# A projection kernel whose opening is reordered: loads on one queue, earlier root, first chunk scaled by ScalarE, weights awaited block by block

## The diff under test

All loads of `project` go out from SyncE, in the order of need: chunk 0, ones, condition, bias, modulation weights, the three weight blocks, chunk 1; before, GpSimd issued the chunks, the constants and the modulation weights, and SyncE the weight blocks. A later chunk's load is issued from SyncE too, ahead of the stores of the chunk two before it, and the loop of stores is unrolled. TensorE awaits `ones` alone for the sum of squares, and the other constants after it. ScalarE takes the root of chunk 0 before the weights' rounding copies, and each copy awaits only its own block. The first chunk's g and b are applied by ScalarE (four Identity activations with scale and bias) in place of VectorE's `tensor_scalar`s, between the copies of the second and third weight blocks. TensorE awaits the split of a weight block only ahead of the first tile that uses it.

```diff
--- before.py
+++ after.py
@@ -72,7 +72,9 @@
         mod_ps = rig.ps("mod_ps", [P, B, 4, KT])
 
         consts_in = rig.sem("consts_in")
-        weights_in = rig.sem("weights_in")
+        ones_loaded = rig.sem("ones_loaded")
+        weights_in = [rig.sem(f"weights_in{j}") for j in range(3)]
+        scaled = rig.sem("scaled")
         weight_hi = rig.sem("weight_hi")
         weights_split = rig.sem("weights_split")
         mod_sums = rig.sem("mod_sums")
@@ -97,28 +99,11 @@
             @block.gpsimd
             def _(pool):
 
-                def load_x(c, par):
-                    pool.dma_start(xc[:, par, :, :], xT[:, c, :, :].rearrange("k p t -> p k t")
-                                   ).then_inc(x_in[par], 16)
-
-                load_x(0, 0)
-                pool.dma_start(ones[:, :], ones_in[:, :]).then_inc(consts_in, 16)
-                pool.dma_start(cond[:, :], cT[:, :]).then_inc(consts_in, 16)
-                pool.dma_start(bias[:, :, :, :], mod_bias[:, :, :, :]).then_inc(consts_in, 16)
-                pool.dma_start(mod_w[:, :, :], modT[:, :, :]).then_inc(consts_in, 16)
-                load_x(1, 1)
-
                 for j in range(3):
                     pool.wait_ge(weight_hi, j + 1)
                     pool.tensor_tensor(w_part[:, 1, j, :, :], w_raw[:, j, :, :],
                                        w_part[:, 0, j, :, :].bitcast(F32), ALU.subtract
                                        ).then_inc(weights_split, 1)
-                with pool.Fori(1, CHUNKS // 2) as it:
-                    for par in range(2):
-                        c = it * 2 + par
-                        pool.wait_ge(h_ready, c - 1)
-                        load_x(c, par)
-
             @block.sync
             def _(sp):
 
@@ -127,21 +112,38 @@
                     sp.sem_inc(qk_stored[s], 32)
                 for s in range(VSLOTS):
                     sp.sem_inc(v_stored[s], 16)
+                def load_x(c, par):
+                    sp.dma_start(xc[:, par, :, :], xT[:, c, :, :].rearrange("k p t -> p k t")
+                                 ).then_inc(x_in[par], 16)
+
+                load_x(0, 0)
+                sp.dma_start(ones[:, :], ones_in[:, :]).then_inc(ones_loaded, 16)
+                sp.dma_start(cond[:, :], cT[:, :]).then_inc(consts_in, 16)
+                sp.dma_start(bias[:, :, :, :], mod_bias[:, :, :, :]).then_inc(consts_in, 16)
+                sp.dma_start(mod_w[:, :, :], modT[:, :, :]).then_inc(consts_in, 16)
                 for j in range(3):
                     sp.dma_start(w_raw[:, j, :, :], wT[j].rearrange("(k p) n -> p k n", p=P)
-                                 ).then_inc(weights_in, 16)
-                with sp.Fori(0, CHUNKS) as c:
+                                 ).then_inc(weights_in[j], 16)
+                load_x(1, 1)
+
+                def store(c):
                     for k in range(TILES):
                         sp.wait_ge(tile_free, c * TILES + BANKS + k + 1)
                         if k < QK:
-                            for part in range(2):
-                                sp.dma_start(qk_scr[k % 2, part, k // 2, c // CPB, c % CPB, :, :],
-                                             out_qk[:, k % SLOTS, part, :]
+                            for half in range(2):
+                                sp.dma_start(qk_scr[k % 2, half, k // 2, c // CPB, c % CPB, :, :],
+                                             out_qk[:, k % SLOTS, half, :]
                                              ).then_inc(qk_stored[k % SLOTS], 16)
                         else:
                             j = k - QK
                             sp.dma_start(v_scr[c // CPB, c % CPB * (CH // P) + j, :, :], out_v[:, j % VSLOTS, :]
                                          ).then_inc(v_stored[j % VSLOTS], 16)
+
+                for c in range(CHUNKS):
+                    if c + 2 < CHUNKS:
+                        sp.wait_ge(h_ready, c + 1)
+                        load_x(c + 2, c % 2)
+                    store(c)
                 for s in range(SLOTS):
                     sp.wait_ge(qk_stored[s], 32 * (QK // SLOTS) * CHUNKS + 32)
                 for s in range(VSLOTS):
@@ -181,14 +183,25 @@
                     if norm_next:
                         norm_hi(c + 1, 1 - par)
 
+                def weights_hi(j):
+                    act.wait_ge(weights_in[j], 16)
+                    act.activation(w_part[:, 0, j, :, :], w_raw[:, j, :, :], ACT.Copy
+                                   ).then_inc(weight_hi, 1)
+
                 act.wait_ge(x_in[0], 16)
                 act.activation(sq[:, :, :], xc[:, 0, :, :], ACT.Square).then_inc(sq_ready, 1)
-                act.wait_ge(weights_in, 48)
-                for j in range(3):
-                    act.activation(w_part[:, 0, j, :, :], w_raw[:, j, :, :], ACT.Copy
-                                   ).then_inc(weight_hi, 1)
                 root(0)
-                norm_hi(0, 0)
+                for j in range(2):
+                    weights_hi(j)
+                act.wait_ge(mod_ready, 1)
+                act.wait_ge(norm_step, NORM)
+                for k in range(KT):
+                    act.activation(xc[:, 0, k, :], xc[:, 0, k, :], ACT.Identity,
+                                   scale=mod[:, 0, 0, k:k + 1], bias=mod[:, 0, 1, k:k + 1]
+                                   ).then_inc(scaled, 1)
+                act.wait_ge(scaled, KT)
+                act.activation(h[:, 0, 0, :, :], xc[:, 0, :, :], ACT.Copy).then_inc(h_hi, 1)
+                weights_hi(2)
                 with act.Fori(0, CHUNKS // 2 - 1) as it:
                     chunk(it * 2, 0, it * 16 + 16, True)
                     chunk(it * 2 + 1, 1, it * 16 + 32, True)
@@ -223,7 +236,8 @@
                         dve.wait_ge(mod_sums, 1)
                         dve.tensor_tensor(mod[:, :, :, :], mod_ps[:, :, :, :], bias[:, :, :, :],
                                           ALU.add).then_inc(mod_ready, 1)
-                        dve.wait_ge(mod_ready, 1)
+                        dve.sem_inc(norm_step, NORM - 2)
+                        return
                     dve.tensor_scalar(gb[:, :, :], mod[:, c // CPB, 0:2, :], 1.0, None, ALU.mult
                                       ).then_inc(norm_step, 1)
                     dve.wait_ge(norm_step, done + 3)
@@ -282,6 +296,8 @@
                     pe.wait_ge(h_ready, c + 1)
                     for k in range(TILES):
                         pe.wait_ge(tile_free, c * TILES + k + 1)
+                        if k < 2 or k == QK:
+                            pe.wait_ge(weights_split, min(k, 2) + 1)
                         n = 0
                         for kt in range(KT):
                             for stat, mov in PASSES:
@@ -300,14 +316,14 @@
                         if norm_next and k == 1:
                             sum_squares(c + 1, False)
 
-                pe.wait_ge(consts_in, 64)
+                pe.wait_ge(ones_loaded, 16)
                 sum_squares(0, True)
+                pe.wait_ge(consts_in, 48)
                 for v in range(4):
                     for kt in range(KT):
                         mm = pe.matmul(mod_ps[:, :, v, kt], mod_w[:, v, kt * P:(kt + 1) * P],
                                        cond[:, :], start=True, stop=True)
                 mm.then_inc(mod_sums, 1)
-                pe.wait_ge(weights_split, 3)
                 with pe.Fori(0, CHUNKS // 2 - 1) as it:
                     chunk(it * 2, 0, True)
                     chunk(it * 2 + 1, 1, True)
```

## The program it belongs to

```python
def _tc_rmsnorm(x, t, gw, gb, bw, bb):
    g = (t @ gw.T + gb)[:, None, :]
    b = (t @ bw.T + bb)[:, None, :]
    inv_rms = jax.lax.rsqrt(jnp.mean(x * x, axis=-1, keepdims=True) + EPS)
    return g * x * inv_rms + b

x1 = x + _attention(_tc_rmsnorm(x, t, g1w, g1b, b1w, b1b), Wq, Wk, Wv, Wo)   # 16 heads of 32
out = x + x1 + _swiglu(_tc_rmsnorm(x1, t, g2w, g2b, b2w, b2b), gate_w, hid_w, out_w)
```

## Where the time went without the edit

| | us |
|---|---|
| median of 3 runs | 3319.98 (3318.2 to 3321.37) |
| the profiled execution | 3314.82, its span 3313.1 |
| PE busy | 3152.1 (95% of the span) |
| DVE busy | 1991.5 (60%) |
| ACT busy | 1421.9 (43%) |
| POOL busy | 1620.2 (49%) |

### Profiler output for the unedited kernel

How to read it: one execution, slowest core, us unless ns; L and a number is a source line. 1 busy time by engine, 2 the same in 40 slices (tenths; PEclk the granted TensorE clock), 3 DMA queues, 4 the chain that set the end, 5 groups by cost and what they waited for, 6 DMA issues and landing times. The chain is left out here.

```text
span 3313.1 us, 38607 instructions
## 1 busy us (share of the span) xinstructions
PE 3152.1 (95%) x14960; PEld 2020.4 (61%) x14960; DVE 1991.5 (60%) x1796; ACT 1421.9 (43%) x2501; POOL 1620.2 (49%) x540
## 2 busy tenths in 40 slices
PE   5999699999999999999999997699999998999999
PEld 4777255455555555555554552478888876888887
DVE  4554678878778788787887871653333347333332
ACT  2221066666666666666666665321111124111111
POOL 2000188888888888888888887312111202212110
PEclk9999599999999999999999998799999999999999
DMA  4444468787777777877878756311000030101001
GB/s 155 176 169 161 103 130 172 155 169 164 163 166 162 166 165 160 167 162 165 170 159 166 145 121 134 134 39 39 20 19 19 32 140 19 39 20 38 19 0 51
DMA packets 120945, 376.87 MB, mean 114 GB/s; under 512 B 11328, under 2 KB 28496, under 8 KB 94048
## 3 DMA queue, kind: packets, MB, share of 16 engines
q0 software_dynamic: 30064, 210.86, 30.7%
q1 hardware_dynamic: 90736, 164.02, 17.1%
HBM read 114.53 MB, written 58.72 MB: 52 GB/s over the span
## 5 line engine op out<-in xcount | busy, mean ns | idle before, releaser
L546 DVE TENSOR_REDUCE p_part<-p_smax 128x1 f32<-128x1024 f32 x1024 | 1185.4, 1217 | 261.8 <-PE p_smax L636 256.9
L532 ACT ACTIVATE p_prob<-p_sT 128x512 f32<-128x512 f32 x2048 | 1081.3, 599 | 580.9 <-PE p_sT L623 567.7
L489 POOL TENSOR_TENSOR p_pair_sum<-p_prob 128x2048 f32<-128x2048 f32 x192 | 882.3, 4595 | 132.0 <-ACT p_prob L532 103.8
L636 PE MATMUL p_smax<-p_kbuf,p_qbuf 96*128 96x512 f32 x2048 | 740.2, 444 | 36.9 <-DMA p_ones<-in_ones 29.8
L1073 PE MATMUL p_bank<-p_h,p_w_part 128*128 128x512 f32 x3072 | 720.0, 390 | 0.0
L623 PE MATMUL p_sT<-p_qbuf,p_kbuf 97*128 97x512 f32 x2048 | 667.0, 403 | 5.0 <-ACT p_prob L532 3.6
L1073 PEld LDWEIGHTS p_bank<-p_h,p_w_part 128*128 128x128 f32 x3072 | 576.6, 188 | 125.8
L636 PEld LDWEIGHTS p_smax<-p_kbuf,p_qbuf 96*128 96x128 f32 x2048 | 331.3, 193 | 408.2 <-DVE p_part L546 281.3
L656 PE MATMUL p_o_ps<-p_prob,p_vbuf 128*32 128x512 f32 x4096 | 493.6, 600 | 0.0
L623 PEld LDWEIGHTS p_sT<-p_qbuf,p_kbuf 97*128 97x128 f32 x2048 | 385.5, 189 | 165.5 <-ACT p_prob L532 85.7
L991 DVE TENSOR_TENSOR p_act_sb<-p_bank,p_act_sb 128x512 f32<-128x512 f32 x128 | 88.5, 692 | 559.9 <-ACT p_act_sb L902 559.9
(11 more groups left out here) (77 smaller groups left out, 1469.9 us busy)
## 6 DMA issues: line engine op xcount, KB each, us to landing
p_total<-p_pair_sum POOLq DMA_DIRECT2D x192, 1024.0 KB, 7.1
qk_scr<-p_out_qk SPq DMA_DIRECT2D x128, 256.0 KB, 2.2
p_kbuf<-qk_scr SPq DMA_DIRECT2D x96, 256.0 KB, 7.7
p_qbuf<-qk_scr SPq DMA_DIRECT2D x96, 256.0 KB, 7.5
p_scratch<-in_w_blocks SPq DMA_DIRECT2D x16, 1536.0 KB, 6.1
p_xc<-in_xT POOLq DMA_DIRECT2D x8, 1024.0 KB, 9.0
v_scr<-p_out_v SPq DMA_DIRECT2D x32, 256.0 KB, 2.3
p_vbuf<-v_scr SPq DMA_DIRECT2D x32, 256.0 KB, 8.3
```

Source lines behind the costliest of these rows:

```text
L489: pool.tensor_tensor(out, prob[:, at, :, :], prob[:, at + 1, :, :], ALU.add).then_inc(pair_added, 1)
L532: act.activation(prob[:, i % TILES, h, :], sT[:, s_bank(n), :], ACT.Exp, scale=SCALE).then_inc(exp_done, 1)
L546: dve.tensor_reduce(part[:, k // 2, k % 2:k % 2 + 1], smax[:, slot, :, :], AX_XY, ALU.max).then_inc(smax_free, 1)
L636: mm = pe.matmul(smax[:, slot, half, :], qbuf[0:ROWS, c % 4, h, q * P:(q + 1) * P], kbuf[0:ROWS, c // CPB % 2, h, kc * CH:(kc + 1) * CH], ...
```

## On the chip

New time over old: 0.9947, so faster.

| | before | after |
|---|---|---|
| median of 6 runs, us | 3319.27 (3314.74 to 3322.40) | 3301.50 (3300.01 to 3303.42) |
| profiled execution, us (its span) | 3314.82 (3313.1) | 3303.42 (3301.6) |
| first projection matmul starts, us | 44.39 | 29.81 |
| the next block's first instruction starts (POOL memset), us | 330.92 | 313.84 |
| that block's first matmul starts, us | 357.30 | 341.59 |

The ratio of the times is 0.9947, 95% interval 0.9934 to 0.9960: faster by 17.8 us (13 to 22). The change acts in the projection, and there the two traces differ by 17.08 us (330.92 - 313.84): 14.58 before the first projection matmul, 2.50 behind it. The hand-over to the next block (from its first instruction to its first matmul), which the change doesn't touch, took 26.38 us before and 27.75 after, and the profiled pair ends only 11.5 us apart.

The account below looks back on a forecast made before the run. The prediction took the first projection matmul's start as the bound, since TensorE hardly idles after it. Its sum was 3319.98 - 18.4 (earlier start) - 1 (sums of squares) = about 3300.6 us, range 3295 to 3308.

Parts of the forecast that it names:

- The bound: First projection matmul: TensorE waits 19.93 us for its start at 44.39, then hardly idles; gain is that start's shift, plus little.
- The three waits: Before the first projection matmul: chunk 0's square starting at 11.76, the root waiting until 27.36, VectorE's 4.24 us copy; all fall.
- The term that was mis-sized: Start of the first projection matmul: about 26 us in place of 44.39, saving 18.4.
- the chunk's arrival: Opening load: chunk 0, alone at the head of a queue, is in at about 6; square at 6.1, before 11.76.
- the scaling: First chunk on ScalarE, from about 19.1: four activations of 0.60 us take 2.4.
- the step that failed: VectorE behind the root of chunk 0: reciprocal and product take 5.84 us, from 12.7 to 18.5.
- The small term: Behind the start: later chunk loads go out behind v stores, giving back about 1 of 5.2 us of sums' cost.
- The other side: Projection: loads on the store queue come late, 4 us of TensorE for each of six chunks, ending about 3326; slower 0.02.

## Looking back

### Why the prediction was right

The forecast was 3300.6 us, in 3295 to 3308, faster; measured was 3301.5, a ratio of 0.9947. The main cause of the gain is the earlier start of the first projection matmul: 44.39 us before, 29.81 after, 14.58 of the 17.8 between the medians.

**The bound.** The prediction said that TensorE hardly idles once the projection has begun, so that the change is worth the shift of that start, plus little. It held: the next block began 17.08 us earlier, 14.58 by the start and 2.50 between the start and the projection's end.

**The three waits.** It named three: chunk 0 behind shared loads, the root of its mean square behind ScalarE's rounding copies of the weights, and VectorE's scaling (by g and b, the modulation) behind GpSimd's subtractions, which give the weights' low parts. Each is real. With one undone at a time in the changed kernel, the first matmul starts at 38.29 (root behind all three copies), 34.70 (loads issued as before) and 32.99 (scaling on VectorE) in place of 29.81, that is 8.48, 4.89 and 3.18 later. These add up to 16.55, more than the 14.58, so they don't simply add; where the chain meets GpSimd's subtractions differs from kernel to kernel. The root's early place alone, put into the kernel before, moved the first matmul by 0.96 us (43.43) and not the time (3321.15 against 3321.23 us, one execution each), since VectorE's scaling then ran into GpSimd's subtractions: four `tensor_scalar`s took 10.22 us in place of 1.91, and ended with the last subtraction at 37.83 plus 1.2. So the root's place is the largest of the three, but only where the scaling doesn't have to wait for GpSimd.

A fourth part was not undone by itself: TensorE awaits each weight block ahead of its first use. With the order chosen for ScalarE, the third block's subtraction ends at 33.99 in the changed kernel (29.12 + 4.87), so a wait for all three blocks would have held the first matmul to about 34.0, some 4.2 us later (an estimate from these rows). In this order the early scaling pays only together with the wait by blocks.

**The term that was mis-sized.** The prediction put the start at about 26 us, a saving of 18.4; it was 29.81, a saving of 14.58. Of the 3.8 missing, 0.75 is the chunk's arrival (the square at 6.85, not 6.1), and 0.53 the scaling: four activations took 2.93, not 2.4. It took the price from the root's activation, which has one constant scale and bias and reads the sums in PSUM, the memory that TensorE writes; the same form as the new one stood in the trace of before, further on, at 0.80 us:

```profile
L889 ACT ACTIVATE p_scratch<-p_scratch,p_gb x16: 797/801/818, 2146.7 to 2798.6; 128x512 f32<-128x512 f32 x16
```

The rest, 2.5 us (3.27 at the start of the scaling, less the 0.75 of the arrival), is the step that failed: VectorE's reciprocal of the root and its product with the chunk were taken at the 5.84 us that they and the modulation's addition took before. The product took 5.25 us in place of 2.29, because GpSimd's first subtraction, 15.56 to 20.07, was in progress when it was due at 16.98. With that subtraction held back until behind the product, the product took 2.29 and the scaling began at 19.55, when the modulation was ready. The same wait had been recognised in the eight-element copy of 4.24 us and was overlooked for the product, which in the kernel before had come due just as one subtraction ended and the next began: there the third subtraction took 6.54 us against 4.5 of the first two, so GpSimd had waited. The Trainium skill's page "SBUF — State Buffer" says, in "Who interferes with whom", that a VectorE instruction with two SBUF inputs contends with a GpSimd instruction that reads SBUF, that the shared ports are an exclusive lock, and that the order of issue decides who blocks. The traces agree: in each of the four kernels with that collision the blocked product, 2.29 us long by itself, ended about 2.15 us after the subtraction that it met, the first in three of them, the third in the other.

**The small term.** About 1 us was expected behind the start, from the v stores no longer meeting the chunk loads; it was 2.50. The waits of VectorE's copies of v for those stores went from 25.9 us to none, and TensorE's waits for the sums beyond the first from 5.2 to 3.8. But with the chunk loads issued from GpSimd as before, the rest of the projection took 284.08 us, as with the change (284.03; 286.53 before), and those sums cost 3.8, though copies of v waited 12.7 us for stores. So the reason given isn't borne out: the loads' new place is not needed for the gain.

Of the 2.50, about 1.25 is the pace of the first 24 matmuls (7.12 us in place of 8.37) and 1.4 the waits for the sums. The pace is TensorE's clock. The first matmuls last 628 ns and the later ones 393 to 398, and 628 is also what they last where the trace shows a granted clock of 0.50, 1.2 of 2.4 GHz (in the kernel with GpSimd held back, behind a wait of 3.09 us). TensorE had stood idle for 19.93 us before and 10.26 after; the trace's record of the clock begins, at full, only at 49.97 and 32.63, which is 5.6 and 2.8 us behind the first matmul. The prediction had no term for this. With one of the three waits put back the 24 matmuls took 7.46 to 7.75, so it isn't shown that all of the 1.25 belongs to the change.

What brings the 1.4 is not settled. The changed kernel and the three with one wait put back took 284.0 to 284.3 us behind the first matmul, the kernel before and the one with the root alone moved 286.5 and 287.4. The first four have the unrolled loop of stores and the other two don't, but that loop was not tried by itself.

**The other side.** The way to be slower, chunk loads that come late behind stores at 4 us for each (a price that no row gave), didn't occur. The load of chunk 3 goes out at 67.53 us; 76.58 before, less the 14.58 of the head, would be 62.0, so it is some 5.5 later against the matmuls. The square that needs it starts at 92.83, right behind the activation ahead of it, and ScalarE waits for no chunk's load after the first.

That a forecast with a term off by 3.8 us still came within 0.9 us of the median is partly luck: 1.5 us more came behind the start, 0.7 from a median before that was lower with six runs (3319.27) than with the three it reckoned from (3319.98), and 0.7 from the medians lying further apart than the traces' 17.08. The spread between executions (7.7 us before, 3.4 after) is as wide as these terms.

### What to carry to other kernels

In a head in which one chain sets the first matmul, follow the chain through every engine: moving one operation ahead is worth nothing if its successor meets the same busy neighbour (the root alone: 9.3 us earlier, 0.96 at TensorE). Where VectorE and GpSimd both work from SBUF, price each VectorE operation at the time when it will run in the new order, not at the duration in the old one; an operation that looked free may have come due in a gap. And a wait between the two that is pushed away from one place can turn up at the next: with GpSimd held back the first matmul started 2.8 us earlier, and the projection ended 1.9 later than with the change, because the new wait stood between matmuls and TensorE's granted clock was at half for 3.4 us behind it.

### What the runs showed of the hardware that was not expected

A GpSimd subtraction in progress held up VectorE's product of 128x2048 (5.25 us, 2.29 alone), its addition of 128x1024 (3.75 us, 1.22 alone), its scaling of 128x512 and even a copy of eight elements for each partition (4.25 us, 0.17 alone); and VectorE's product in progress stretched the subtraction behind it to 6.5 us, from 4.5. ScalarE's copies and activations in the same stretch kept their times (1.91 and 0.80 us). Not all of VectorE's work was held up: its reciprocal of 128x512 took 3.35 us with a GpSimd subtraction in progress throughout (22.19 to 25.54, with the root put behind the copies), the same as without, and additions with one input in PSUM kept their 0.18 us (128x32) and 0.69 us (128x512).

TensorE's clock fell to half (granted 0.50 from 37.95 to 41.35 us) behind a wait of 3.09 us in the middle of the projection, in the kernel with GpSimd held back; the waits of 0.56 us at the same place in the changed kernel left it at full.

The hand-over to the next block, the same code in all kernels, took between 26.3 and 27.8 us from its first instruction to its first matmul: 1.5 us that no part of the change explains.
